# Non-local attention: five probability tiles of each chunk added on VectorE, the row sums in one round on TensorE

### What is the reference?

```python
xf = x.reshape(b, n, c)
theta = jnp.einsum('bnc,cd->bnd', xf, w_theta) + b_theta      # d = 32
phi   = jnp.einsum('bnc,cd->bnd', xf, w_phi) + b_phi
g     = jnp.einsum('bnc,cd->bnd', xf, w_g) + b_g
f = jax.nn.softmax(jnp.einsum('bnd,bmd->bnm', theta, phi), axis=-1)
y = jnp.einsum('bnm,bmd->bnd', f, g)
out = jnp.einsum('bnd,do->bno', y, w_out) + b_out
return x + out.reshape(b, h, w, -1)
```

### Which lines change?

VectorE adds tiles 18 to 22 of each chunk into a buffer `folded` with four adds, in units 10 (one), 11 (two) and 12 (one) of the chunk, each behind that unit's maxima. The row sums take `added`, `folded` and tiles 23 and 24: four tiles instead of eight. The exponentials that reuse the buffers of tiles 18 to 22 wait for these adds instead of for the row sums.

```diff
     ADDED = 18
+    BESIDE = range(ADDED, ADDED + 5)
+    FOLDS = len(BESIDE) - 1
...
+        folded, folds_done = sb("folded", [P, NQ]), sem("folds_done")
...
                 if what == "Z":
                     pe.wait_ge(probs_ready, tile_of(m, NK - 1) + 1)
                     pe.wait_ge(adds_done, adds_of(m, ADDED - 1))
-
-                    summed = [(0, added[:, m % 2, :])] + [(int(t == NK - 1), probs[:, tile_of(m, t) % PROBS, :]) for t in range(ADDED, NK)]
+                    pe.wait_ge(folds_done, (m + 1) * FOLDS)
+
+                    summed = [(0, added[:, m % 2, :]), (0, folded[:, :])] + [(int(t == NK - 1), probs[:, tile_of(m, t) % PROBS, :]) for t in range(BESIDE[-1] + 1, NK)]
...
                             if mb < ADDED:
                                 act.wait_ge(adds_done, adds_of(cb, mb))
+                            elif mb in BESIDE:
+                                act.wait_ge(folds_done, cb * FOLDS + max(mb - BESIDE[0], 1))
                             else:
                                 act.wait_ge(side_mm, AT["Z", cb] + 1)
...
+            def fold(c, m):
+
+                first = m == BESIDE[1]
+                dve.wait_ge(probs_ready, tile_of(c, m) + 1)
+                if first and c:
+                    dve.wait_ge(side_mm, AT["Z", c - 1] + 1)
+                if not first:
+                    dve.wait_ge(folds_done, c * FOLDS + m - BESIDE[1])
+                dve.tensor_tensor(folded[:, :], probs[:, tile_of(c, m - 1) % PROBS, :] if first else folded[:, :], probs[:, tile_of(c, m) % PROBS, :], ALU.add).then_inc(folds_done, 1)
...
                 for _ in beside[n]:
                     side_job(at)
                     at += 1
+                for m in {PAIRS - 3: BESIDE[1:2], PAIRS - 2: BESIDE[2:4], PAIRS - 1: BESIDE[4:5]}.get(n % PAIRS, ()) if n < UNITS else ():
+                    fold(n // PAIRS, m)
```

### Where does the old version spend its time?

The page is one execution under the profiler, slowest core; times in us unless marked ns, Lnnn a source line. Parts: engine busy times, 40 slices in busy tenths (PEclk is TensorE's granted clock), DMA queues, the critical chain, the costliest instruction groups (busy, mean ns, idle before and its releaser), DMA issues. The chain is left out here.

```text
span 781.7 us, 16733 instructions; the slowest of 8 cores (775.3 to 781.7 us)
## 1 busy us (share of the span) xinstructions
PE 642.3 (82%) x7124; PEld 371.2 (47%) x7124; DVE 490.7 (63%) x741; ACT 335.6 (43%) x665; POOL 254.8 (33%) x177
## 2 busy tenths in 40 slices
PE   8999999999988887999865728788786877793684
PEld 3443444344336666666642425444443543572652
DVE  4757666766387677899974663386473475466335
ACT  2344454544545448666513414327516247312123
POOL 4074686677762001988850001020010020000200
PEclk8999999999997899999998869999999899998659
DMA  3200000000000000000000000000000000000001
GB/s 74 61 16 3 1 1 3 1 1 2 1 1 1 1 3 1 3 3 3 3 3 1 0 1 2 1 1 1 1 2 1 1 1 1 1 1 1 2 1 42
DMA packets 13830, 4.76 MB, mean 6 GB/s; under 512 B 11901, under 2 KB 13757, under 8 KB 13757
## 3 DMA queue, kind: packets, MB, share of 16 engines
q1 hardware_dynamic: 13037, 3.41, 2.0%
q10 hardware_dynamic: 720, 0.28, 0.2%
HBM read 2.89 MB, written 0.80 MB: 5 GB/s over the span
## 5 line engine op out<-in xcount | busy, mean ns | idle before, releaser
L469 DVE TENSOR_REDUCE nl_part<-nl_banks 112x1 f32<-112x448 f32 x196 | 111.5, 618 | 58.9 <-PE nl_banks L270 58.0
L549 POOL TENSOR_TENSOR nl_added<-nl_added,nl_probs 128x448 f32<-128x448 f32 x112 | 129.0, 1152 | 42.9 <-DVE nl_nmax_cols L484 24.7
L440 ACT ACTIVATE nl_probs<-nl_banks 128x448 f32<-128x448 f32 (+1 forms) x175 | 85.7, 541 | 88.6 <-PE nl_banks L324 88.6
L270 PE MATMUL nl_banks<-nl_phi,nl_theta 32*112 32x448 f32 x392 | 119.6, 571 | 0.0
L315 PE MATMUL nl_banks<-nl_theta,nl_phi 32*128 32x448 f32 x350 | 91.9, 568 | 0.0
L1060 POOL TENSOR_TENSOR nodes<-tri_area,tri_v2s 128x1792 f32<-128x1792 f32 x20 | 79.9, 4035 | 16.3 <-ACT tri_area L898 9.3
L1060 DVE TENSOR_TENSOR tri_area<-tri_area,tri_banks 128x1792 f32<-128x1792 f32 x36 | 71.1, 2013 | 3.5 <-ACT tri_banks L964 3.2
L1691 POOL TENSOR_TENSOR gat_sq<-tokens 128x896 f32<-128x896 f32 x3 | 5.0, 1679 | 147.2 <-DVE tokens L1784 147.2
L270 PEld LDWEIGHTS nl_banks<-nl_phi,nl_theta 32*112 32x112 f32 x392 | 40.0, 170 | 25.7 <-DVE nl_part L469 20.2
L315 PEld LDWEIGHTS nl_banks<-nl_theta,nl_phi 32*128 32x128 f32 x350 | 31.3, 184 | 35.8 <-ACT nl_probs L440 26.1
L841 PE MATMUL tri_banks<-tri_area,tri_v1s 128*16 128x112 f32 x1152 | 35.6, 266 | 12.8 <-DVE tri_area L1060 12.8
(11 more groups left out here) (257 smaller groups left out, 1172.5 us busy)
## 6 DMA issues: line engine op xcount, KB each, us to landing
out_dram<-fft_Y SPq DMA_DIRECT2D x8, 98.0 KB
nl_x_in<-in_x_dram SPq DMA_DIRECT2D x3, 160.0 KB
gat_wvp<-in_graph_wvp_dram SPq DMA_DIRECT2D x2, 192.0 KB
nl_x_in<-in_x_dram SPq DMA_DIRECT2D x4, 64.0 KB, 3.6
gat_wqk<-in_graph_wqk_dram SPq DMA_DIRECT2D x1, 256.0 KB
fft_tab<-in_dft_dram SPq DMA_DIRECT2D x1, 146.0 KB, 2.1
nl_x_in<-in_x_dram SPq DMA_DIRECT2D x1, 144.0 KB
nl_w_both<-in_nonlocal_w_both_dram ACTq DMA_DIRECT2D x1, 128.0 KB, 4.3
```

Source lines behind the costliest of these rows:

```text
L270: mm = pe.matmul(bank[0:TT, 0:NQ], projected[THETA][r:r + D, q:q + TT], over, start=True, stop=True)
L440: act.activation(probs[0:KT[m], i % PROBS, :], ps[0:KT[m], S_BANKS[i % 4], 0:NQ], ACT.Exp).then_inc(probs_ready, 1)
L469: dve.tensor_reduce(part[:, t, kc:kc + 1], ps[0:TT, BANK[n], 0:NQ], AX.X, ALU.max).then_inc(dve_out, 1)
L549: pool.tensor_tensor(to, probs[:, tile_of(c, 0) % PROBS, :] if m == 1 else to, probs[:, tile_of(c, m) % PROBS, :], ALU.add).then_inc(adds_ ...
```

### What were the times without the change?

| | us |
|---|---|
| median of 3 runs | 785.54 (785.31 to 790.33) |
| the profiled execution's own time | 783.89 |
| its span, slowest core (775.3 to 781.7 over the cores) | 781.7 |
| busy in the span: TensorE, VectorE, ScalarE, GpSimd | 642.3, 490.7, 335.6, 254.8 |

### Faster or slower?

Run time went up by 1.6%.

The changed kernel takes 797.62 us (792.64 to 801.08) against 785.42 us: a ratio of 1.016, 95% interval 1.011 to 1.0209. It is slower by 12 us.

What follows compares the result with a forecast made beforehand. TensorE was taken to set the pace in the non-local stage. Five chunks gaining 0.4 us and two gaining 0.74 us gave 3.5 us off 785.5, so 782.0 us, between 779.5 and 787.0.

Steps and rivals of the forecast that it cites:

- The round that is saved, 0.74 us a chunk: Non-local stage, TensorE: dropping one of two rounds of row sums saves 1.70 - 0.96 = 0.74 us a chunk, 5.2 us in seven.
- An add of 0.57 us: VectorE, non-local stage: each of 28 added adds over 448 columns takes an estimated 0.57 us, from a line through two other adds.
- a wait of the row sums for the fourth add, 0.3 us a chunk: Chunk boundary: the fourth add ends near 127.1 us, so row sums that began at 126.91 us wait 0.3 us, with semaphore delay.
- gaining 0.4 us each: First five chunks of the non-local stage: each gains about 0.4 us after the row sums' wait.
- That GpSimd's adds had slack: Chunk boundary: GpSimd's adds, three in 3.68 us from 120.40 us, have ended before the row sums and keep their slack.
- its rival at 1.2 us an add and 790 us: Five chunks: VectorE's adds slow to 1.2 us beside GpSimd, row sums start about 2 us late, 790 us; slower by over 1%: 0.05.
- the last two, where no maxima are left for VectorE, gain the full 0.74 us: Last two of seven chunks: VectorE has no maxima left, so each gains the full 0.74 us.

### Why was the prediction wrong?

It said that one of two rounds of row sums is saved at 0.74 us a chunk, that VectorE's four adds would cost 0.3 us of that in five chunks and nothing in the last two, and that the kernel would end at 782.0 us. It took 797.62 us, 1.6% more than before.

The loss has two main causes. In five of the seven chunks VectorE's adds and GpSimd's adds held each other up, and VectorE's longer list delayed the next scores: a chunk took 28.67 us instead of 27.73. At the end of the stage the last chunk's four adds stood behind 17 us of other work in VectorE's list, and the row sums waited for them: from the last copy of the turned maxima to the last reciprocal it took 37.8 us instead of 32.3 to 33.4.

- **The round that is saved, 0.74 us a chunk: right by itself, and worth nothing beside the adds.** With one round and no adds a chunk took 27.03 us instead of 27.73, 0.70 us less, and the kernel 781.24 us (ratio 0.9891, 0.9823 to 0.9959). But with the adds a chunk took 28.67 us whether the row sums were one round or two.
- **An add of 0.57 us: right only where GpSimd is idle or begins second.** Alone it took 0.61 us. Beside GpSimd's adds it took up to 1.37 us, and two in a row 2.08 us. In the first five chunks VectorE's first three adds fall on GpSimd's adds of tiles 15 to 17 and the last on GpSimd's first add of the next chunk. That is the first main cause: with an operation of the same length that reads one SBUF tile, a sum over its columns, a chunk fell from 28.67 to 27.46 us, 1.21 us, some 6 us over five chunks. The Trainium skill says the same (SBUF — State Buffer, section "SBUF: two separate sides"): a VectorE instruction with two SBUF inputs and a GpSimd instruction that reads SBUF exclude each other, and the one that starts second waits for the first to end. The trace agrees in both orders, but for an overlap of about 0.1 us: where GpSimd began first, at 125.61 us, VectorE's add grew to 0.92 us; where VectorE began first, in a run with three of GpSimd's adds a chunk cut to 8 columns, its add stayed at 0.61 us and GpSimd's next whole add grew from 1.13 to 1.43 us.
- **The path by which the adds cost time, a wait of the row sums for the fourth add, 0.3 us a chunk: wrong.** The prediction let the adds reach TensorE only through the fourth add, for which the row sums wait. They did wait, 0.5 us a chunk, but that was not what lengthened the chunk: with all adds kept, but the row sums in two rounds and waiting for none of them, it was just as long, 28.67 us. What the adds delay is the rest of VectorE's list. The copy of y, the finished product with the values, and the next two maxima stand behind the last add, and TensorE's next scores wait for these maxima; in both runs the next product with the values started 3.50 us behind the start of the last add. Instead of gaining 0.4 us each, these chunks lost 0.94 us.
- **That GpSimd's adds had slack: true and beside the point.** They did end before the row sums. What mattered was when they were running. The prediction had this contention as its rival at 1.2 us an add and 790 us, and gave it too little weight, 0.05 for everything slower by over 1%: the row of GpSimd's three adds from 120.40 us stood right beside the place where the new adds would go.
- **The step that failed worst: "the last two, where no maxima are left for VectorE, gain the full 0.74 us".** For the last chunk it was taken that VectorE without maxima is free. It was not: it does about 17 us of preparation for the later stages there, and the four adds stand behind it in VectorE's list. The row sums, which had run beside the preparation, kept TensorE waiting for 8.1 us; their round and their copy then stood between the adds and the output product, and the round ran at the lower level of the clock. That is the second main cause: the end of the stage took 37.8 us against 32.3 to 33.4, and with the last chunk summed as before it was 32.4 us again and the kernel took 791.53 us instead of 797.62. In the chunk ahead of it the copy of the row sums did come earlier, by 0.64 us.
- **The change without these two.** With VectorE's operations reading one SBUF tile and the last chunk summed as before, the kernel took 783.52 us against 784.10 (ratio 0.9991, 0.9958 to 1.0024). Of the round's 0.70 us a chunk, 0.43 is eaten by the operations even without contention (27.46 against 27.03 us). So even the undisturbed change would gain about 0.3 us a chunk, less than this measurement can tell from nothing.
- **The sum.** Taken in the order round, operations, contention, the chunk lengths differ by -0.70 + 0.43 + 1.21 = +0.94 us; in another order the shares are others, as the round saves nothing once the adds are there. Five times 0.94 is 4.7 us, and the end takes 5 us more; the median span of the cores grew by 10.8 us. The rest of the 12 us lies within the interval (9 to 16 us). In the profiled execution the two longest cores, 798.6 and 799.0 us, also had a lower clock in the stage that follows (0.74 to 0.84 of full speed from 248 to 420 us on core 0, against 0.83 to 1.00 on core 2). Whether the change brought that about was not tried; single executions of the kernel before also had a core at 789 to 790 us and a granted clock of 0.91 beside others at 776 to 784 us.

### What carries over to other kernels?

Ahead of moving an elementwise operation to VectorE, look in the timeline at what GpSimd does in the same microseconds: two adds that cost 0.61 and 1.13 us alone cost both engines time here, where both read two SBUF tiles, and slack of the one engine doesn't help. That an operation reads only one SBUF tile doesn't settle it: a sum over one tile ran undisturbed, but `tensor_scalar` operations on one tile took 1.00 to 1.06 us instead of 0.17 to 0.22. Follow what stands behind the new operation in the in-order list, and not only the reader of its result. A change that is repeated per chunk must be read at the last chunk by itself, in the full list of the engine that gets the work: an operation that stands behind a long unrelated piece in an in-order list turns that piece into a wait for its readers. Gaps of an engine are no proof of room; here even undisturbed operations in its gaps ate 0.43 of the 0.70 us saved.

### What did the runs show of the hardware?

The wait between the two engines is nearly whole, not a slowdown in proportion: GpSimd's add from 125.61 to 126.74 us left VectorE's add of 126.31 us 0.43 us to wait, and 0.43 + 0.61 = 1.04 us against 0.92 measured, so only about 0.1 us of the add overlaps. In the other order it is the same: VectorE's add from 68.98 to 69.59 us left GpSimd's add of 69.17 us 0.42 us to wait, and 0.42 + 1.13 = 1.55 us against 1.43 measured. Both engines lose when they alternate: three GpSimd adds lost 1.04 us and the first three VectorE adds beside them 0.87 us (0.74 + 2.08 against 0.61 + 1.34). A reduction over one SBUF tile, 0.61 us, lost nothing and cost GpSimd nothing beside the same adds, and neither did a copy of 448 columns from PSUM to SBUF. A `tensor_scalar` on one SBUF tile did lose: on 2 columns it took 1.00 us beside GpSimd's adds and 0.17 us without them.

During TensorE's wait of 8.1 us the granted clock fell to 0.68 on average and stayed at 0.50 in the 7 us behind it, though the engine was busy there for 5.1 us.
